# VectorE's order in the drain and in split chunks 1 and 2: third norm, prefix sum and tile table moved, pieces in pairs

## What was changed

VectorE's instructions are put in another order; only `counts`, two products of TensorE, moves as well. Nothing is added or left out.

- In the drain, the last chunk's third norm comes right behind four pieces of the weights' rests, ahead of the first choice. The first choice's maximum, the second choice and its maximum move among the blocks of chunk 0.
- TensorE's `counts` runs before block 1 of chunk 1 rather than behind it.
- In chunk 1 the pieces come in pairs between a block's product and its rest. The prefix sum's five steps are cut two and three, `slot_rows` goes to block 3, the gate of the shared expert and `shared_out(0)` to block 0.
- In chunk 2 the tile table is cut: `tiles_over` (one comparison of 128x2304) in block 1, the sum of the same size in block 2; the rest of chunk 3's input moves from block 2 to block 3.
- `shared_out` of a chunk runs behind the product of the next chunk's block 0, rather than ahead of it.

```diff
--- before.py
+++ after.py
@@ -1243,8 +1243,7 @@
 
                 for f in range(1, NF):
                     gate_up_s(u, f)
-                    if f == 1 and isinstance(u, int) and u == CS:
-                        counts()
+
                     if f >= 2:
                         down_s(u, f - 2)
                 if more:
@@ -1303,6 +1302,7 @@
             begin_s(CS)
             down(0, 5)
             pe.wait_ge(ld_late, 16 * NLATE)
+            counts()
             pe.wait_ge(x3t_save, 16 * CH)
             for u in range(CS, CB):
                 shared_s(u, u < CB - 1)
@@ -1709,8 +1709,9 @@
                 step(dve.tensor_tensor(te(1, r), desc(r), over_e(PK1, r), ALU.is_equal))
                 step(dve.scalar_tensor_tensor(te(3, r), te(1, r), -4.0, te(2, r), ALU.mult, ALU.add))
 
-            def second_choice(r):
-                choice_max(r, 3, M2)
+            def second_choice(r, ahead=False):
+                if not ahead:
+                    choice_max(r, 3, M2)
                 choice_at(r, 3, M2, PK2)
                 step(dve.tensor_tensor(te(2, r), desc(r), over_e(PK2, r), ALU.is_equal))
                 both = dve.tensor_tensor(te(4, r), te(1, r), te(2, r), ALU.add)
@@ -1736,11 +1737,14 @@
 
             tot = CUM[1]
 
-            def running_counts():
+            def tile_counts():
 
                 dve.wait_ge(rt_ps, 1)
                 step(dve.tensor_copy(CUM[0][:, 16:48, :], pT[1][:, :].rearrange("p (t e) -> p t e", e=E)))
-                for i in range(5):
+
+            def running_counts(first, n):
+
+                for i in range(first, n):
                     a, b = CUM[i % 2], CUM[(i + 1) % 2]
                     step(dve.tensor_tensor(b[:, 16:48, :], a[:, 16:48, :], a[:, 16 - (1 << i):48 - (1 << i), :], ALU.add))
 
@@ -1773,10 +1777,13 @@
                 step(dve.tensor_scalar(SLOT[:, 0, :], SMALL[:, 7, :], float(XW // 2), None, ALU.mult))
                 dve.tensor_scalar(SLOT[:, 1, :], SMALL[:, 8, :], float(XW // 2), 1.0, ALU.mult, ALU.add).then_inc(slots_rdy, 1)
 
-            def tile_experts():
+            def tiles_over():
 
                 ends = end[0][:, None, 8:24].to_broadcast((P, SH, E))
                 step(dve.tensor_tensor(GE, IOTA[:, :, None].to_broadcast((P, SH, E)), ends, ALU.is_ge))
+
+            def tile_experts():
+
                 step(dve.tensor_reduce(TMP[0][:, 0:SH], GE, AX_X, ALU.add))
 
                 dve.tensor_scalar(EID[:, :, :], TMP[0][:, 0:SH].rearrange("p (s a) -> p a s", a=2), float(E - 1), float(EW),
@@ -1805,47 +1812,57 @@
             probabilities(EARLY)
             hid(0, 2)
             second_residual(last)
+            for i in WORDER[0:4]:
+                w_split(i)
+            third_norm(last)
+            choice_max(EARLY, 2, M1)
             hid(0, 3)
-            choice_max(EARLY, 2, M1)
-            third_norm(last)
             first_choice(EARLY, True)
             hid(0, 4)
-            second_choice(EARLY)
-            for i in WORDER[0:4]:
-                w_split(i)
+            choice_max(EARLY, 3, M2)
             logits(last, pT[1])
             less_max(LATE)
+            second_choice(EARLY, True)
             hid(0, 5)
-            for i in WORDER[4:6]:
-                w_split(i)
             probabilities(LATE)
             first_choice(LATE)
             second_choice(LATE)
+
+            def pieces(*order):
+
+                for n in order:
+                    w_split(WORDER[n])
+
+            hid_s(CS, 0, lambda: pieces(4, 5))
             shared_gate()
-
-            def first_round():
-                shared_out(0)
-
-            def fifth_round():
-                weights()
-                slot_rows()
-
-            rounds = (((6, 7, 8), first_round), ((9, 10), running_counts), ((11, 12), first_slots),
-                      ((13, 14), lambda: split_x(CS + 1)), ((15,), fifth_round), ((16,), slots))
-            for f, (order, stage) in enumerate(rounds):
-                hid_s(CS, f, lambda i=WORDER[order[0]]: w_split(i))
-                for n in order[1:]:
-                    w_split(WORDER[n])
-                stage()
-            shared_out(CS)
+            shared_out(0)
+            pieces(6)
+            tile_counts()
+            running_counts(0, 2)
+            hid_s(CS, 1, lambda: pieces(7, 8))
+            running_counts(2, 5)
+            hid_s(CS, 2, lambda: pieces(9, 10))
+            pieces(11)
+            first_slots()
+            hid_s(CS, 3, lambda: pieces(12, 13))
+            slot_rows()
+            split_x(CS + 1)
+            hid_s(CS, 4, lambda: pieces(14, 15))
+            weights()
+            hid_s(CS, 5, lambda: pieces(16))
+            slots()
             for u in range(CS + 1, CB):
                 for f in range(NF):
                     hid_s(u, f)
-                    if u == CS + 1 and f == 0:
+                    if f == 0:
+                        shared_out(u - 1)
+                    if u == CS + 1 and f == 1:
+                        tiles_over()
+                    if u == CS + 1 and f == 2:
                         tile_experts()
-                    if f == 2:
+                    if f == (3 if u == CS + 1 else 2):
                         split_x(u + 1)
-                shared_out(u)
+            shared_out(CB - 1)
 
 
             def copy_w(n, b, w):
```

## What the kernel has to compute

```python
x = x + attn(layernorm(x), ...)
x = x + xattn(layernorm(x), ctx, ...)
h = layernorm(x)                                    # the third norm
shared = silu(h @ sg.T) * (h @ su.T) @ sd.T         # width 704
shared = shared * sigmoid(h @ shared_gate.T)
probs = softmax(h @ gate_w.T)                       # 16 experts
rw, sel = top_k(probs, 2); rw = rw / rw.sum(-1)
h_e = silu(h @ wg[e]) * (h @ wu[e])                 # for the selected experts
out = x + shared + sum(rw * (h_e @ wdn[e]))
```

## The kernel as it stood

| | |
|---|---|
| time, median of 3 (lowest to highest) | 683.21 us (682.3 to 684.28) |
| profiled execution, its own time | 682.76 us |
| profiled execution, its span | 681.0 us |
| TensorE (PE) busy, share of the span | 650.2 us, 95% |
| VectorE (DVE) busy | 418.0 us, 61% |
| ScalarE (ACT) busy | 292.6 us, 43% |
| GpSimd (POOL) busy | 228.1 us, 34% |
| VectorE busy from 360 to 410 us of the span | 44.9 of 50 us |
| the 64 scatters begin, first and last | 401.6 us, 486.7 us |
| load of scattered rows (520 KB), issue to landing | 3.7 us (median) |

### Its profile

The page is one execution under the profiler, slowest core; times in us unless marked ns, Lnnn a source line. Parts: engine busy times, 40 slices in busy tenths (PEclk is TensorE's granted clock), DMA queues, the critical chain, the costliest instruction groups (busy, mean ns, idle before and its releaser), DMA issues.

```text
span 681.0 us, 15996 instructions
## 1 busy us (share of the span) xinstructions
PE 650.2 (95%) x6208; PEld 498.4 (73%) x6209; DVE 418.0 (61%) x948; ACT 292.6 (43%) x555; POOL 228.1 (34%) x242
## 2 busy tenths in 40 slices
PE   7999999989999999999899998999999999999996
PEld 7888888865566666667567777888876666666885
DVE  4655456325678767786569885443555555453688
ACT  2444444456555656541453223333325454444421
POOL 3222224000105432341100037777505656566100
PEclk8999999999999999999999988999999999999998
DMA  7951111100301101111001003952314545452793
GB/s 242 324 224 46 44 43 43 43 3 2 128 1 64 35 29 64 63 62 63 32 31 63 1 24 113 360 202 98 112 57 130 168 142 169 140 164 84 283 364 126
DMA packets 41890, 74.67 MB, mean 110 GB/s; under 512 B 6448, under 2 KB 29936, under 8 KB 40816
## 3 DMA queue, kind: packets, MB, share of 16 engines
q1 hardware_dynamic: 34336, 55.76, 23.7%
q0 software_dynamic: 6528, 17.90, 7.3%
q10 hardware_dynamic: 976, 0.33, 0.3%
HBM read 33.91 MB, written 31.67 MB: 96 GB/s over the span
## 4 chain that ended last, share of the span: by engine, by line
PE 76%; DVE 17%; issue 3%; ACT 2%; DMA 1%; POOL 0%; DVEq 0%; SPq 0%; ACTq 0%; POOLq 0%
PE pO L834 22%; PE pK L834 19%; PE pF L834 16%; PE pT L834 11%; PE pT L1318 2%; PE pT L1048 2%; DVE X L1904 2%; PE pT L854 1%; DVE ARENA L1397 1%; DVE WQO L1651 1%; DVE ln_st L1387 1%; PE pF L1339 1%; DMA WKV<-in_wkT 1%; DVE X L1623 1%; DVE ARENA L1489 1%
## 5 line engine op out<-in xcount | busy, mean ns | idle before, releaser
L834 PE MATMUL pO<-SPLIT 128*128 128x256 f32 (+2 forms) x600 | 92.9, 303 | 4.2 <-DVE SPLIT L1655 4.2
L834 PEld LDWEIGHTS pO<-SPLIT 128*128 128x128 f32 (+1 forms) x600 | 82.6, 190 | 12.3 <-DVE SPLIT L1655 5.0
L560 POOL DMA_INDIRECT slots_x<-XN,SLOT x64 | 67.8, 1060 | 67.8 <-DVE SLOT L1774 48.6
L475 POOL TENSOR_SCALAR ln_ve<-ln_mv 128x4 f32<-128x4 f32 x24 | 6.3, 261 | 230.1 <-DVE ln_mv L1391 217.3
L834 PE MATMUL pT<-SPLIT 128*128 128x256 f32 (+1 forms) x480 | 74.6, 308 | 0.0
L834 PEld LDWEIGHTS pT<-SPLIT 128*128 128x128 f32 x480 | 65.1, 190 | 10.3 <-issue 5.3
L834 PE MATMUL pK<-SPLIT 128*128 128x512 f32 x252 | 68.5, 408 | 3.8 <-DVE WQO L1651 2.5
L772 ACT CAST SPLIT<-WQO 128x512 fp32r<-128x512 f32 (+1 forms) x42 | 26.0, 620 | 100.3 <-DVE WQO L1651 98.8
L834 PE MATMUL pK<-ARENA,XN 128*64 x288 | 65.9, 382 | 2.1 <-DVE XN L1854 1.3
L834 PEld LDWEIGHTS pK<-SPLIT 128*128 128x128 f32 x252 | 46.1, 193 | 14.7 <-DVE WQO L1651 4.3
L834 PEld LDWEIGHTS pK<-ARENA,XN 128*64 128x64 f32 x288 | 38.0, 137 | 23.2 <-issue 6.3
(11 more groups left out here) (237 smaller groups left out, 1447.3 us busy)
## 6 DMA issues: line engine op xcount, KB each, us to landing
slots_x<-ARENA SPq DMA_DIRECT2D x13, 720.0 KB, 6.9
XN<-slots_x SPq DMA_DIRECT2D x18, 520.0 KB, 3.7
XN<-ARENA SPq DMA_DIRECT2D x8, 512.0 KB, 3.4
XT<-ARENA SPq DMA_DIRECT2D x8, 512.0 KB, 3.1
ARENA<-in_wgu SPq DMA_DIRECT2D x2, 2048.0 KB, 15.6
XN<-rows_y SPq DMA_DIRECT2D x4, 1024.0 KB, 8.7
ARENA<-rows_y SPq DMA_DIRECT2D x4, 1024.0 KB, 17.0
X<-in_x SPq DMA_DIRECT2D x7, 512.0 KB, 6.9
```

The source lines that it names most:

```text
L560: pool.indirect_dma_start(pairs_x, bass.IndirectOffsetOnAxis(ap=SLOT[:, j, t:t + 1], axis=0), XN3T[:, t, 2 * j:2 * j + D + 2], None).then_ ...
L834: return pe.matmul(out_, lhsT, rhs, start=start, stop=stop, **kw)
```

## A guess before measuring

The prediction took TensorE to bound the kernel, waiting for VectorE where the change acts. 9.8 us to be won less 3.2 us of new waits gave 6.6 us; it forecast 676.9 us, range 675.0 to 679.8.

## Measured

Faster: a run takes 0.87% less time than it did.

Measured in turns with the kernel before, the kernel after took 677.25 us (median; 674.48 to 679.26) against 682.34 us (681.94 to 684.28). The ratio is 0.9913, 95% interval 0.9887 to 0.9940: 4.1 to 7.7 us faster. The profiled execution has a span of 676.9 us against 681.0 us; its parts are busy as before (VectorE 418.1 us, TensorE 650.4 us), since nothing was taken out.

A forecast was written before the change was run, and what follows sets the result against it.

The forecast's parts named there:

- What was to be won, 9.8 us: Between 356 and 412 us: TensorE's waits and the low clock behind two of them, up to 9.8 us.
- 6.5 us of waits: TensorE's four waits: third norm 1.1, weights' rests 1.3, chunk 1's last block 1.6, gate product behind tile table 2.5 us.
- 3.3 us of low clock: Behind the last two waits: mean clock 0.61 over 4.4 us and 0.74 over 6.0 us, costing 3.3 us.
- New waits, 3.2 us: Counts wait 0.5 us for the second choice; chunk 1's down products wait 2.7 us for pieces 9, 12 and 14.
- The slack of the scatters, 5.2 us: Experts' start: scattered rows land about 494 us, TensorE comes at 499.3; with slots about 2 us earlier, 6.6 us just fits.
- The strongest case against: Chunk 1's close waits hold the clock low, slots and scatters come late: about 683 or 685 us; chance of slower 0.03.
- The sum of 6.6 us: Net gain before the experts: 9.8 us to be won less 3.2 us of new waits.

## Review

### Why the prediction was right, and which terms were off

**The main cause.** The kernel became faster because TensorE no longer waits behind a long row of VectorE's instructions in chunk 2 of the shared expert. Before, the tile table (two instructions of 2.55 us) stood between the gate product of block 0 and that of block 1; TensorE waited 2.5 us for the latter and then ran at a mean clock of 0.74 for 6 us. VectorE's timeline in the kernel before, and TensorE's block that waited:

```profile
404.98 2.55 DVE L1779 TENSOR_TENSOR ARENA<-IOTA,ARENA 128x2304 f32<-128x2304 f32 x1
407.56 2.55 DVE L1780 TENSOR_REDUCE ARENA<-ARENA 128x144 f32<-128x2304 f32 x1
...
410.30 0.68 DVE L1651 TENSOR_TENSOR WQO<-WQO,pF 128x512 f32<-128x512 f32 x1
...
411.04 2.93 PE L834 MATMUL pK<-SPLIT 128*128 128x512 f32 x6 [2.46 <-DVE WQO L1651]
```

With the tile table alone cut in the kernel before, it took 680.2 us against 683.5 us, by the ratio 3.6 of the 5.9 us that the whole change gives; with this part alone undone in the kernel after, the ratio to before went from 0.9913 to 0.9950 (the two intervals just overlap), and TensorE ended chunk 5, the last chunk before the experts, 3.7 us later. That is about half of the 7.1 us by which the whole change brings TensorE sooner to that point; the rest are shorter waits in the drain and in chunk 1, and the low clock ahead of the table. (Positions are counted from a mark ahead of the change, the start of chunk 0's first down products.) VectorE's timeline in the kernel after shows both halves with a product of the gates between them:

```profile
405.43 2.55 DVE L1783 TENSOR_TENSOR ARENA<-IOTA,ARENA 128x2304 f32<-128x2304 f32 x1
408.02 0.69 DVE L1651 TENSOR_TENSOR WQO<-WQO,pF 128x512 f32<-128x512 f32 x1
409.46 0.69 DVE L1655 TENSOR_TENSOR SPLIT<-WQO,SPLIT 128x512 fp32r<-128x512 f32 x1 [0.76 <-ACT SPLIT L772]
410.07 2.55 DVE L1787 TENSOR_REDUCE ARENA<-ARENA 128x144 f32<-128x2304 f32 x1
```

The Trainium skill, "Trainium Architecture — The Big Picture", section "Inside one NeuronCore", says that each engine has its own stream of instructions and that they synchronize through semaphores only. The trace agrees: TensorE's 2.5 us ended with a product of 0.68 us on VectorE, which VectorE began without idle time behind the table.

**What was to be won, 9.8 us: right in the waits, too simple in the clock.** The prediction added 6.5 us of waits and 3.3 us of low clock. All four waits are gone. But in the kernel before, the low clock ahead of the table (1.7 us) cost nothing: in an execution of that kernel, changed only in that it leaves out four of the 64 scatters (and writes zeros to their rows), where the clock stayed up there, TensorE waited 3.8 us for gate products instead of 2.5 us and reached the end of chunk 5 at the same 142.7 us behind the mark. While VectorE sets the pace, a faster TensorE only waits longer. Once the table was out of the way it was worth something, so that the sum holds for the whole change: 9.8 us less the new waits of 2.9 us is 6.9 us, and TensorE won 7.1 us.

**New waits, 3.2 us: right.** Placing VectorE's new order by the durations of the trace gave 0.5 us ahead of the counts and 2.7 us for pieces 9, 12 and 14 in chunk 1. Measured were 0.7 and 2.2 us, at those three places: 0.39, 0.24 and 1.57 us. The longest, in TensorE's timeline of the kernel after:

```profile
392.41 1.67 PE L834 MATMUL pO<-SPLIT 128*128 128x256 f32 x12 [1.57 <-DVE SPLIT L1635]
```

So TensorE won 7.1 us before the experts, where 6.6 us were forecast. Undone one at a time in the kernel after, the parts cost TensorE 3.7 us (tile table), 1.9 us (drain and counts) and 1.1 us (chunk 1), 6.7 us together. The last holds a low clock of about 1.7 us (a mean of 0.72 from 396 to 402 us) that followed a wait of 1.6 us in that execution, and that did not follow the same wait in two others: the kernel before with four scatters fewer and with the tile table cut.

**The slack of the scatters, 5.2 us, so that all just fits: this step was off.** The experts start when the scattered rows have been loaded back, and the prediction let that load be there 5.2 us before TensorE in the kernel before. It was worked out with the median landing of a load, 3.7 us. The first load did land in 3.7 us in the kernel before, but took 5.4 us in the profiled execution of the kernel after, and 5.1 us in that with the tile table alone cut; with 5.1 to 5.4 us the slack is 3.5 to 3.8 us. The slots were ready 2.9 us sooner behind the mark (46.5 us, before 49.4), not 2, and the load was issued 2.3 us sooner, so 5.8 to 6.1 us fit. TensorE, 7.1 us sooner, waited 1.3 us for it. Behind that wait one of before is gone, 1.28 us ahead of the first expert's product, since VectorE copies the experts' weights meanwhile: that product came 6.6 us sooner (496.37 - 353.25 = 143.1 us behind the mark, before 501.63 - 351.96 = 149.7), so the wait cost 0.5 us. The clock fell behind the wait, to a mean of 0.71 over 1.5 us and 0.52 over the next 2.6 us, and from that product to the end 1.2 us more were lost. 7.1 - 0.5 - 1.2 = 5.4 us is what the profile shows at the end of the span. With four of the 64 scatters left out the wait and the low clock were gone and the profile kept all 7.1 us; in the kernel before the same cut changed nothing (ratio 0.9994).

**The granted clock has two levels.** The Trainium skill, "TensorE: Matmul & The Clock Gate", section "The HAM clock gate (the "warmup" mystery)", names two states of the gate, 1.2 GHz and 2.4 GHz. The trace agrees: the granted clock is 0.50 of full speed from 497 to 498 us, where an expert product takes 0.63 us, and 1.00 from 499 us, where the same product takes 0.38 us; a mean such as 0.74 is a stretch with both levels in it.

**The strongest case against did not come.** The prediction's way to a slower kernel had the new waits in chunk 1 hold the clock low, and the slots, and with them the scatters, come late. The waits came where they were placed, but the granted clock was 1.00 from 350 to 420 us, and the slots came sooner.

**How near the number is, and what of that is luck.** The sum of 6.6 us taken from the measured 683.21 us gives 676.6 us; the forecast of 676.9 us lies 0.3 us above it with no term for that. Between the medians the gain is 5.1 us, by the ratio 5.9 us. The new waits came out 0.3 us smaller than forecast, and the start of the experts took back 1.7 us in the profiled execution that the prediction had at nothing. That the median lies 0.35 us from the forecast is partly luck, because the seven executions of the kernel after fall in two groups, 674.5 to 675.1 us and 677.3 to 679.3 us, with the forecast between them.

**What the spread follows.** It follows the granted clock: the three fastest executions had a mean of 0.998, the four others 0.991 to 0.993. In 17 executions of the kernel before (682.1 to 685.3 us) the mean was never above 0.995. A part of the low clock does not belong to the change. TensorE has a wait of 1.9 us at 337 us in the kernel before and after alike; in the profiled execution of the kernel after the clock was low behind it (0.83 from 335 to 345 us), in that of the kernel before it was not. The profiled execution of the kernel after took 678.7 us and belongs to the slower group.

**What stays open.** The wait for the load and the low clock behind it cost 1.7 us in the profiled execution. With four scatters fewer the ratio was 0.9901, hardly under 0.9913, and at a mean clock of 0.998 the two kernels took nearly the same (675.1 and 675.2 us against 674.5 to 675.1 us). So the scatters' part in the typical execution is not shown, only in the profiled one. Nor is it shown why the first load took longer in some executions, or why the clock falls behind a wait in one execution and not in another. And what the drain's and chunk 1's order give by themselves lies inside the measurement's uncertainty: the five executions with the drain's old order took 676.7 to 680.5 us, the five with chunk 1's 676.7 to 681.1 us.

### What to carry to other kernels

Where one engine serves another in program order, look for its longest uninterrupted row of work between two things that the other waits for, and cut that row so that each part fits behind work that the other has in hand; nothing has to be removed for it. Before counting a low clock as a gain, ask whether the engine would only have waited longer with the full clock. And when a stage is to start sooner, work out when its data arrives from the slowest landing seen, not the median: here 5.2 us of slack were 3.5 us. For effects of 1 to 2 us, compare profiles from a mark ahead of the change, and look at the granted clock of every execution before a difference is put down to the edit: here one kernel's executions differ by up to 4.8 us, with means of 0.991 to 0.998.

### What the runs showed of the hardware

- The same load of 520 KB, the first after the scatters, took 3.6 or 3.7 us from issue to landing in four executions (before, after with the tile table whole, and both with four scatters fewer), and 5.1 us (before with the tile table cut) and 5.4 us (after) in two others. With the drain's old order TensorE began 5.35 us after the issue, having waited for the landing; with chunk 1's old order it began 4.25 us after the issue without a wait.
- Waits of about the same length did not always bring a low clock. Behind 1.3 us at the experts' start the clock fell to 0.50 in the kernel after, and behind 1.1 us in the one with the old drain it stayed at 1.00. Behind the 1.6 us at the end of chunk 1 it fell in the kernel before and in the kernel after with chunk 1's old order, and not in the kernel before with four scatters fewer or with the tile table cut. At the 2.5 to 2.9 us behind the whole tile table it fell in all three executions that have this wait (before, before with four scatters fewer, after with the table whole).
